# A fused four-layer graph network: slot-wise extremes, an unrolled return, and weighing rows of the selection as they become final

## The edit

Selection: a row is multiplied with its weight once the network has written it for the last time, behind the first pair of rows of the next layer; the order of the summed rows follows. The marks of the next turn stay where they were. Return: the loops are unrolled, `AGG` is transposed without a staged copy by GpSimd, the ring is three deep instead of two, and ten matmuls into an unread bank follow the first three transposes. Extremes: a turn is one slot of sixteen graphs instead of two slots of eight, with one mark of 128 x 2048 instead of two of 128 x 1024; maximum and minimum are kept in `MAXQ` and `MINQ`, so that nothing is joined; PSUM has four buffers instead of three; the first gather waits for the first of the twenty pad operations only.

```diff
@@ -843,7 +843,10 @@
                     self.first_last = max(n for n, rows in enumerate(self.plan) for r in rows if min(r[0]) < slots)
                     writes = [w for rows in self.plan for _, _, low, high in rows for w in low + high]
-                    order = sorted(self.outputs, key=lambda m: writes.index(home[m]))
+                    last_written = {w: n for n, rows in enumerate(self.plan) for _, _, low, high in rows for w in low + high}
+                    order = sorted(self.outputs, key=lambda m: (last_written[home[m]], writes.index(home[m])))
+                    self.final_in = [[m for m in order if last_written[home[m]] == n] for n in range(len(layers))]
+                    self.home_of = {m: home[m] for m in order}
                     self.homes = [home[m] for m in order]
                     self.orders = [m - self.outputs[0] for m in order]
                     self.weight_row = self.outputs[0] - slots // 2 + MIDDLE
@@ -995,9 +998,16 @@
                             dve.wait_ge(copied[k], pieces_before[n + 1])
                         sums_seen = 0
                         marks = list(range(turns[n + 1].slots)) if n + 1 < len(turns) else []
+                        def weigh(orders):
+                            for m in orders:
+                                dve.wait_ge(kept, orders_before[n] + m - t.outputs[0] + 1)
+                                row = t.cells[:, t.home_of[m], :]
+                                nc.vector.tensor_tensor(row, row, t.om[:, m - t.outputs[0], :], ALU.mult).then_inc(weighted, 1)
                         for layer, rows in enumerate(t.plan):
                             before = 0
-                            for one, other, low, high in rows:
+                            for at, (one, other, low, high) in enumerate(rows):
                                 step.wait(before)
                                 before = (len(low) > 0) + (len(high) > 0)
@@ -1009,6 +1019,8 @@
                                     step(nc.vector.tensor_tensor(t.rows(low), t.rows(one), t.rows(other), ALU.min))
                                 if high:
                                     step(nc.vector.tensor_tensor(t.rows(high), t.rows(one), t.rows(other), ALU.max))
+                                if at == 0 and layer > 0:
+                                    weigh(t.final_in[layer - 1])
                                 for _ in range(2):
                                     if layer > 0 and marks:
                                         mark(n + 1, marks.pop(0))
@@ -1017,10 +1029,7 @@
                                 dve.sem_inc(first_read, 1)
                         for r in marks:
                             mark(n + 1, r)
-                        dve.wait_ge(kept, orders_before[n + 1])
-                        for m, w in zip(t.orders, t.homes):
-                            row = t.cells[:, w, :]
-                            nc.vector.tensor_tensor(row, row, t.om[:, m, :], ALU.mult).then_inc(weighted, 1)
+                        weigh(t.final_in[-1])
                     def make_weights():
@@ -1052,75 +1061,66 @@
         def stage_return():
...
+            widened, turned, copied, returned, added = [sem("ret_" + n) for n in ("widened", "turned", "copied", "returned", "added")]
+            RING_AT = 3
+            p4 = [take([N, QG, N]) for _ in range(QUADS)]
+            t4 = [take([N, QG, C]) for _ in range(RING_AT)]
             with ExitStack() as ps:
...
+                tp = [ps.enter_context(nc.psum_tensor(f"ret_tp{u}", [N, 2, N], F32)) for u in range(RING_AT)]
+                rp = [ps.enter_context(nc.psum_tensor(f"ret_rp{u}", [N, QG, C], F32)) for u in range(RING_AT)]
+                warm = ps.enter_context(nc.psum_tensor("ret_warm", [N, QG, N], F32))
                 block = ps.enter_context(nc.Block())
+                def quad(q):
+                    return slice(q * QG, q * QG + QG)
                 @block.gpsimd
                 def _(pool):
-                    staged.begin(pool)
-                    with pool.Fori(0, QUADS // 2) as i:
-                        for u in range(2):
-                            q = i * 2 + u
-                            turned.wait(pool, q, behind=2)
-                            nc.gpsimd.tensor_copy(a4[u], AGG[:, bass.ds(q * 2, 2), :]).then_inc(staged.sem, 1)
-                            returned.wait(pool, q, behind=2)
-                            nc.gpsimd.tensor_copy(p4[u], PT[:, bass.ds(q * QG, QG), :]).then_inc(staged.sem, 1)
+                    for q in range(QUADS):
+                        nc.gpsimd.tensor_copy(p4[q], PT[:, quad(q), :]).then_inc(widened, 1)
                 @block.tensor
                 def _(pe):
...
+                    def turn(q):
+                        if q >= RING_AT:
+                            pe.wait_ge(copied, q - RING_AT + 1)
                         for pair in range(2):
...
+                            mm = nc.tensor.transpose(tp[q % RING_AT][:, pair, :], AGG[:, q * 2 + pair, :], identf[:])
+                        mm.then_inc(turned, 1)
+                    def put_back(q):
+                        pe.wait_ge(widened, q + 1)
+                        pe.wait_ge(copied, q + 1)
+                        if q >= RING_AT:
+                            pe.wait_ge(added, q - RING_AT + 1)
                         for g in range(QG):
...
+                            mm = nc.tensor.matmul(rp[q % RING_AT][:, g, :], p4[q][:, g, :], t4[q % RING_AT][:, g, :], start=True, stop=True)
+                        mm.then_inc(returned, 1)
+                    for q in range(RING_AT):
+                        turn(q)
+                    for _ in range(10):
+                        nc.tensor.matmul(warm[:], onesb[:], PT[:, 0:QG, :], start=True, stop=True)
+                    for q in range(QUADS):
+                        put_back(q)
+                        if q + RING_AT < QUADS:
+                            turn(q + RING_AT)
                 @block.scalar
                 def _(act):
...
+                    for q in range(QUADS):
+                        act.wait_ge(turned, q + 1)
+                        if q >= RING_AT:
+                            act.wait_ge(returned, q - RING_AT + 1)
+                        nc.scalar.copy(t4[q % RING_AT].rearrange("n g c -> n (g c)"),
+                                       tp[q % RING_AT][:].rearrange("n p c -> n (p c)")).then_inc(copied, 1)
                 @block.vector
                 def _(dve):
...
+                    for q in range(QUADS):
+                        dve.wait_ge(returned, q + 1)
+                        nc.vector.tensor_tensor(H[:, quad(q), :], H[:, quad(q), :], rp[q % RING_AT][:], ALU.add).then_inc(added, 1)
@@ -2093,15 +2093,19 @@
         def stage_extremes():
...
+            prep, marked, filled, maxed, flipped, minned = [sem("x_" + n) for n in (
+                "prep", "marked", "filled", "maxed", "flipped", "minned")]
+            DEEP, BANKS, XG = 3, 4, 2 * SG
+            TURNS = B // XG * SLOTS
+            hot = [take([N, XG * N], BF16) for _ in range(DEEP)]
             pad = take([N, SLOTS, B], BF16)
             minus, twice = take([N, N], BF16), take([N, N], BF16)
...
+            def some(n):
+                return slice(n // SLOTS * XG, (n // SLOTS + 1) * XG)
             with ExitStack() as ps:
...
+                gat = [ps.enter_context(nc.psum_tensor(f"x_gat{b}", [N, 2, SG, C], F32)) for b in range(BANKS)]
                 block = ps.enter_context(nc.Block())
                 @block.gpsimd
@@ -2114,32 +2118,33 @@
                 @block.tensor
                 def _(pe):
                     def absent(n, half):
...
+                        first = n // SLOTS * XG + half * SG
+                        return pad[:, n % SLOTS, first:first + SG].unsqueeze(2).broadcast_to([N, SG, C])
                     def gather(n):
...
+                        if n < SLOTS:
+                            pe.wait_ge(prep, 3 + n)
+                        if n >= BANKS:
+                            pe.wait_ge(minned, n - BANKS + 1)
+                        pe.wait_ge(marked, n + 1)
                         for half in range(2):
...
+                            piece = gat[n % BANKS][:, half]
                             nc.tensor.matmul(piece, minus, absent(n, half), start=True, stop=True)
...
+                            for g in range(half * SG, half * SG + SG):
                                 for part in range(3):
...
+                                    mm = nc.tensor.matmul(piece[:, g % SG, :], hot[n % DEEP][:, g * N:(g + 1) * N],
+                                                          PARTS[:, part, n // SLOTS * XG + g, :], start=False, stop=True,
+                                                          skip_group_check=True)
                         mm.then_inc(filled, 1)
                     def flip(n):
                         pe.wait_ge(maxed, n + 1)
                         for half in range(2):
...
```

(113 more changed lines are left out.)

## The program it belongs to

```python
# layer 0: quantiles over each node's thinned neighbours
h = relu(layernorm(x))
vals = where(nd[..., None], h[:, None, :, :], inf)
s = sort(vals, axis=2)
for tau, w in zip((0.25, 0.5, 0.75), (0.25, 0.5, 0.25)):
    pos = tau * max(nv - 1, 0)
    v_lo, v_hi = s at floor(pos), s at ceil(pos)
    agg = agg + w * (v_lo + (pos - floor(pos)) * (v_hi - v_lo))
out = h + agg
y = relu(out @ W1 + b1) @ W2 + b2
...
# layer 2: means, spreads and extremes over the neighbours
h_mod = concat(h_i, h_j) @ W_pre + b_pre
mx = max(where(adj > 0, h_mod, -1e9), axis=2)
mn = min(where(adj > 0, h_mod, 1e9), axis=2)
m = concat([mean, mx, mn, std])
```

## Baseline

| | before |
|---|---|
| median of 3 runs | 1388.92 us (1381.67 to 1391.2) |
| profiled execution, its own time | 1387.08 us |
| its span | 1385.2 us |
| busy in the span: PE, DVE, ACT, POOL | 916.8, 1091.4, 423.2, 362.0 us |
| selection, 145 to 504 us: DVE busy, PE busy, granted clock | 337.55 us, 225.47 us, 0.75 |
| return, 504.5 to 544 us: DVE busy, PE busy, granted clock | 6.71 us, 35.99 us, 0.53 |
| ahead of the first gather of the extremes, 899 to 912 us: DVE, PE, POOL busy | 2.48 us, 0.14 us, 10.86 us |
| extremes, 912 to 1160 us: DVE busy, PE busy, granted clock | 243.41 us, 197.69 us, 0.99 |
| marks of the extremes (L2156): count, mean of one, two in a row | 160, 422 ns, 0.75 us |

### Profiler output for the unedited kernel

One profiled execution on the slowest core, in us unless ns is written; L12 is line 12 of the kernel. 1 busy time (PEld: TensorE's weight loads), 2 busy tenths in 40 slices (PEclk: granted clock), 3 DMA queues, 4 the chain that ended last, 5 costly groups with the idle time before them and its releaser, 6 DMA issues. The chain is left out here.

```text
span 1385.2 us, 30578 instructions
## 1 busy us (share of the span) xinstructions
PE 916.8 (66%) x12687; PEld 690.1 (50%) x12687; DVE 1091.4 (79%) x1698; ACT 423.2 (31%) x834; POOL 362.0 (26%) x406
## 2 busy tenths in 40 slices
PE   6785877658667058605887003658877886993998
PEld 5564544325445056204775002445555554992997
DVE  4896998999999942675886998669999996876443
ACT  6693323222123001415886402500000002442332
POOL 8570000000000022143775531620000002883111
PEclk9897989778678555856998555879999997996999
DMA  8000000000000000000000000000000000000001
GB/s 185 2 2 2 2 2 2 2 1 2 1 3 3 0 0 0 1 2 1 1 0 1 0 1 11 1 2 2 3 2 3 2 2 1 1 1 14 13 20 32
DMA packets 28997, 11.29 MB, mean 8 GB/s; under 512 B 19648, under 2 KB 28864, under 8 KB 28864
## 3 DMA queue, kind: packets, MB, share of 16 engines
q1 hardware_dynamic: 28864, 9.39, 3.1%
HBM read 7.28 MB, written 2.10 MB: 7 GB/s over the span
## 5 line engine op out<-in xcount | busy, mean ns | idle before, releaser
L1009 DVE TENSOR_TENSOR room<-room 128x512 f32<-128x512 f32 (+4 forms) x213 | 162.6, 768 | 25.0 <-PE se_agg L933 10.4
L1011 DVE TENSOR_TENSOR room<-room 128x512 f32<-128x512 f32 (+4 forms) x210 | 161.7, 771 | 0.7
L2130 PEld LDWEIGHTS x_gat<-PARTS,room 128*128 128x128 bf16 x3840 | 132.2, 99 | 19.6 <-issue 0.8
L2130 PE MATMUL x_gat<-PARTS,room 128*128 128x64 bf16 x3840 | 139.6, 194 | 0.0
L1073 POOL COPY room<-room 128x256 f32 x16 | 6.4, 402 | 401.1 <-PEq L175 401.1
L956 ACT COPY room<-se_gat 128x320 f32<-128x320 f32 (+5 forms) x124 | 55.8, 456 | 179.4 <-PE se_gat L907 155.9
L933 PE MATMUL se_agg<-room,identf 128*128 128x512 f32 (+2 forms) x144 | 59.3, 571 | 69.5 <-DVE room L1023 69.5
L907 PE MATMUL se_gat<-room,PARTS 128*64 128x80 bf16 (+5 forms) x2880 | 102.2, 224 | 0.4 <-issue 0.4
L2127 PE MATMUL x_gat<-room 128*128 128x512 bf16 x160 | 62.2, 389 | 54.6 <-DVE room L2175 34.1
L893 PE MATMUL se_gat<-room,onesb 128*128 128x320 bf16 (+5 forms) x124 | 46.1, 371 | 66.2 <-DVE room L989 61.7
L2166 DVE TENSOR_TENSOR room<-room,x_gat 128x1024 f32<-128x1024 f32 x72 | 87.4, 1214 | 0.4 <-PE x_gat L2130 0.4
(11 more groups left out here) (398 smaller groups left out, 2464.8 us busy)
## 6 DMA issues: line engine op xcount, KB each, us to landing
room<-in_adj_dram SPq DMA_DIRECT2D x16, 256.0 KB, 5.2
X<-in_x_dram SPq DMA_DIRECT2D x4, 512.0 KB, 6.3
out_dram<-X SPq DMA_DIRECT2D x16, 128.0 KB, 2.0
room<-in_L_gnn_W_post_dram SPq DMA_DIRECT2D x2, 96.0 KB, 2.3
room<-in_L_gnn_b_dram SPq DMA_DIRECT2D x3, 64.0 KB, 2.9
room<-in_L_gnn_W_dram SPq DMA_DIRECT2D x2, 64.0 KB, 1.9
w<-in_L_gnn_W_dram SPq DMA_DIRECT2D x3, 32.0 KB, 2.8
room<-in_L_gnn_att_W_dram SPq DMA_DIRECT2D x1, 64.0 KB, 2.5
```

The costliest lines, as they stand in the source:

```text
L1009: step(nc.vector.tensor_tensor(t.rows(low), t.rows(one), t.rows(other), ALU.min))
L1011: step(nc.vector.tensor_tensor(t.rows(high), t.rows(one), t.rows(other), ALU.max))
L2130: mm = nc.tensor.matmul(piece[:, g, :], marks[:, g * N:(g + 1) * N], PARTS[:, part, s * SG + g, :], start=False, stop=True, skip_group_che ...
```

## Timing with the edit

New time over old: 0.9673, so faster.

| | before | after |
|---|---|---|
| median | 1390.06 us (4 runs, 1381.67 to 1391.31) | 1343.41 us (4 runs, 1338.59 to 1349.27) |
| ratio, with 95% interval | | 0.9673 (0.9633 to 0.9714) |
| span of the profiled execution | 1385.2 us | 1336.8 us |

What follows compares the result with a forecast made beforehand. VectorE was taken to bound selection and extremes, TensorE at a granted clock of 0.53 the return. Terms -11 - 15 - 24.5 = -50 us; with some weight on a clock staying low, 1341 us, range 1326 to 1360.

Steps and rivals of the forecast that it cites:

- -11 us in the selection: Selection: weighing rows earlier lets TensorE sum while VectorE sorts; -8 us of waits and about 3 us at the last sum.
- -15 us in the return: Return: no wait for staged copies and a risen clock; 16 quads end near 528 instead of 544 us.
- -24.5 us in the extremes: Extremes: earlier TensorE start -9.8 us, sixteen joins gone -9.7 us, eighty wider single marks -5 us; VectorE stays the bound.
- Wait for the pads: Extremes: TensorE begins after the first of 20 pad operations instead of the last, -9.8 us.
- Joins and wider marks: Extremes: sixteen joins of about 0.6 us go, -9.7 us; eighty pairs of marks become eighty double-width ones, -5 us.
- the ten matmuls raise the clock: Return: ten 512-wide matmuls, some 4.3 us, come first and the clock rises; if it stays low, +2.5 us.
- 19 us from quads at the high clock: Return: with the clock risen, about 1.15 us a quad instead of 2.35, over 16 quads.
- VectorE's waits for the sums: Selection: these waits, 10.4 us in all, should mostly go once rows are weighed earlier, -8 us.
- -3 us for the last sum: End of the selection: the last sum, whose copy by ScalarE begins at 503.70, should end about 3 us earlier.

## Looking back

### Why the prediction was right in its total, and wrong in the selection and in what keeps the clock

Forecast were 1341 us, between 1326 and 1360, out of -11 us in the selection, -15 us in the return and -24.5 us in the extremes. Measured were 1343.4 us, and by the spans of the two traces -0.8, -19.8 and -24.9 us. The main cause of the gain is the extremes stage, 24.9 us shorter because VectorE, which bounds it, starts 10 us earlier and has fewer and wider instructions; second is the return, where TensorE keeps its high clock. Put into the kernel before alone, the new extremes made it 1.8% faster and the new return 1.4%; the new weighing alone gave 0.34%, with an interval from 1.0% faster to 0.3% slower.

**Extremes: right, term by term.** VectorE was busy for 245.8 of its 260.3 us before, so each of its instructions that goes is time won.
- Wait for the pads: forecast 9.8 us. The first gather stood behind all twenty pad operations of GpSimd (10.30 us), of which it needs one. Putting that wait back into the kernel after lengthened the stage from 235.4 to 245.5 us.
- Joins and wider marks: forecast 9.7 + 5 us. VectorE's busy time in the stage fell from 245.78 to 229.67 us. From start to start, a pair of joins took 1.21 us, 9.7 us for the eight pairs; two marks took 0.67 us and the wide one 0.60 to 0.61 us, some 5 us for 80 turns. A turn went from 2.94 to 2.87 us.

**Return: the direction was right, the size and the cause of the clock were not.** The forecast said that ten wide matmuls would raise the clock from its low level, at a cost of 4.3 us. The clock was high already. In both kernels it rises while the sums at the end of the selection run: in the kernel before from 0.50 to 1.00 near 499.8 us. In the hand-over from the selection to the return of the kernel before, TensorE was then busy for 0, 0.44 and 0.59 of three microseconds (it waited for staged copies by GpSimd), the clock fell back to 0.50 near 506.6 us and stayed there for the rest of the return, although TensorE was then busy for 35 of 37.7 us. In the kernel after the transposes read the sums directly, TensorE idles for only 0.7 us, and the clock does not fall. The runs split the 19.8 us:
- the clock: 15 us. The old loop took 40.7 and 40.8 us at a clock of 0.54, and 25.8 us at 1.00, in the run with the new weighing alone, in which the clock survived the same hand-over. With ten matmuls whose result nothing reads put ahead of it, the old loop also kept the clock and took 27.4 us.
- unrolled, a deeper ring and no staged copy: 6.6 us, from 25.8 us to the 19.2 us of the new return without the ten matmuls, both at 1.00.
- the ten matmuls: +1.7 us, from 19.2 to 20.9 us. Without them the kernel took 1344.0 us instead of 1343.4, and the clock was 1.00 throughout.

So the step that failed here is "the ten matmuls raise the clock": they ran at the high clock (2.32 us for ten, where 4.3 us had been put down), and in the one trace of the new return without them the clock stayed high too. What keeps it high in the kernel after is not separated. Behind the old weighing the old loop lost it in both traces; with the ten matmuls put in, the old loop and the new return kept it, in one trace each. Behind the new weighing, where the clock rises 1.2 to 1.6 us before the last sum ends instead of 3.6 to 3.9 us, it was kept in all four traces, with the old loop and without the ten as well. So the direct transposes may or may not be needed for it; the new return without the ten behind the old weighing was not run. The forecast had 19 us from quads at the high clock, less 4.3 us for the ten; measured were 21.5 us, less 1.7 us. That the clock was high as forecast, for another reason, is luck.

The Trainium skill, TensorE: Matmul & The Clock Gate, "What's actually happening", has two states of this clock, 1.2 GHz when TensorE is idle and 2.4 GHz when it is busy. Two levels are what these traces show, 0.50 and 1.00, with values between only where it changes. But in the kernel before the return stood at 0.50 while TensorE was busy for 35 of 37.7 us; that does not fit the page, and the measurement decides: a well filled stage at the low clock did not win it back.

**Selection: wrong.** The forecast took VectorE's waits for the sums (10.4 us) as waits that earlier weighing shortens, and put down -8 us, and -3 us for the last sum. Two things were missed.
- In TensorE's program the sums of a turn stand behind the whole gather of the next turn. At the longest wait the last row was weighed by 230.8 us, but the gather ended at 232.65 us; then came six sums in 4.14 us, exactly as before, and VectorE waited 4.81 us where it had waited 3.96. In all it waited 9.4 to 10.4 us for sums in four traces with the old weighing, and 11.5, 11.9, 18.5 and 19.0 us in four with the new one. Rows ready early are of no use to an engine that is not there yet.
- At the end of the selection there is no next gather, and three of the twelve rows were in fact summed early. But the remaining sums then ran at the low clock until about 500.5 us, 1.3 us before the stage ended, where before the clock had risen by 499.8 us, in one unbroken row of sums, 3.9 us before the end. The copy of the last sum began 3.9 us after VectorE's last weighing ended, instead of 3.4 us.

Not tried: sums placed between the pieces of the gather. It is open what they would give, since in those turns TensorE has the gather and the sums to do before the next turn can start, whatever their order.

The total came out near the forecast by luck, because 4.8 us more in the return and about 3 us of variation in untouched stretches stood against the 10 us that the selection did not give.

### What to carry to other kernels

Before moving work earlier on one engine, look in the consumer's program order for what stands ahead of it there: results that are ready early help only if the consumer is free to take them. At the seam between two stages, read the granted clock microsecond by microsecond: behind a hand-over of three microseconds with TensorE busy for 1.0 of them the stage took 15 us more in two traces, and in a third it did not. Ten matmuls whose result nothing reads, put into that gap, kept the clock in the one trace taken (27.4 us for the stage instead of 40.7). In the extremes, where VectorE was busy for 94% of the stage, counting its instructions that go, and the preparation that the first of them waits for, gave the gain to within a microsecond.

### What the runs showed of the hardware

At the low clock the return kept TensorE busy for 36 us of 40.7 us with narrow f32 matmuls (128x64) and transposes, in two traces, and the clock, once it had fallen at the start, never rose. The same instructions at the high clock kept it at 1.00 in a loop that was busy for only 21.3 of 25.8 us. The mostly idle hand-over did not always lose the clock: busy 0, 0.44 and 0.59 of three microseconds it fell in the kernel before, and likewise (0.01, 0.40, 0.57) in the kernel with the new extremes alone, while much the same hand-over kept it in the kernel with the new weighing alone (0.63 of 2.60 us busy), where the clock had risen 1.6 us before the hand-over instead of 3.9. What decides between the two is open. In the selection the same gather ran at either level in different executions, which moved the selection by some 6 to 7 us (396.0 against 401.9 to 402.2 us with the old weighing).
